# Flamingo block: attention loop in another order, scores by four row groups

### What does this kernel compute?

```python
def _mha(q, k, v, mask, Wq, bq, Wk, bk, Wv, bv, Wo, bo):
    ...
    scores = jnp.einsum('bhqd,bhkd->bhqk', qh, kh) / SCALE
    scores = jnp.where(mask[:, None, :, :], scores, NEG_FILL)
    attn = jax.nn.softmax(scores, axis=-1)
    out = jnp.einsum('bhqk,bhkd->bhqd', attn, vh)
    out = out.transpose(0, 2, 1, 3).reshape(B, -1, D_MODEL)
    return out @ Wo.T + bo
...
x = x + jnp.tanh(g_xattn[0]) * _L0_xattn_ref(_layernorm(x, axis=-1), ctx_1024, ctx_1024, mask_BxSxS2_bf1, ...)
x = x + jnp.tanh(g_ffn[0]) * _L0_ffn_ref(_layernorm(x, axis=-1), ...)   # top 2 of 8 experts, silu(x wg) * (x wu), wd
```

### What was edited?

The scores of a channel half are computed by four matmuls of 32 rows (two heads each), each into a bank of its own, with a compact key array of 160 columns; a host-side permutation of the heads lets one predicated copy over the four banks replace four copies. The transposed probabilities use banks 4, 5 and again 4. The attention steps are in another order on TensorE, VectorE, ScalarE and GpSimd, and the first two tiles stand behind all query projections.

```diff
-S_HEADS = 512 // KP
+RG = 4
+RH = HC // RG
+PR = P // RG
...
-        kbd = old("kbd", [P, B * KC * HC * KP])
+        kbd = old("kbd", [P, B, KC, RH, KP])
...
 # GpSimd
             def attend(t, u):
                 if has(t, 0) and has(t, 2):
                     fill(t, u)
+                if has(t, 4):
+                    scale(t - 4, u)
                 if has(t, 1):
                     subtract(t - 1, 1 - u)
-                if has(t, 4):
-                    scale(t - 4, u)
...
-            add_bias(0, 6)
+            add_bias(0, 12)
             subtract(0, 0)
-            add_bias(6, 10)
             subtract(1, 1)
-            add_bias(10, NT)
+            add_bias(12, NT)
...
 # ScalarE
-                bank, lo, cols = ((3, 0, 512), (4, 4, 512), (5, 8, 256))[n]
+                bank, lo, cols = ((4, 0, 512), (5, 4, 256), (4, 6, 512))[n]
...
                 if has(t, 2):
                     for n in range(3):
                         probs(t - 2, u, n)
-                if has(t, 4):
-                    normalise2(t - 4, u)
-                if has(t, 1):
-                    exps(t - 1, 1 - u)
                 if has(t, 3):
                     out_t(t - 3, 1 - u)
                 if has(t, 4):
+                    normalise2(t - 4, u)
+                    copy_rows(t - 4, u)
+                if has(t, 1):
+                    exps(t - 1, 1 - u)
+                if has(t, 4):
                     route_t(t - 4, u)
-                    copy_rows(t - 4, u)
...
-            exps(0, 0)
             for t in range(NT - 2, NT):
                 transposed(t - 2, t % 2)
                 normalise(t, t % 2)
             transposed(NT - 2, 0)
             transposed(NT - 1, 1)
+            exps(0, 0)
...
 # TensorE
+            def probs_t(t, u, n):
+                if n == 0:
+                    pe.wait_ge(exp_done, t + 1)
                     if has(t, 1):
                         pe.wait_ge(pt_done, 3 * t)
+                if n == 1 and has(t, 2):
+                    pe.wait_ge(x2_done, t - 1)
+                if n == 2:
+                    pe.wait_ge(pt_done, 3 * t + 1)
+                bank, chunks = ((4, (0, 1, 2, 3)), (5, (4, 5)), (4, (6, 7, 8, 9)))[n]
...
             def scores(t, u, b, ranked=None):
                 pe.wait_ge(now_done, t + 1)
-                cut = S_HEADS * KP
-                for c in range(KC):
-                    k0 = b * (KC * HC * KP) + c * HC * KP
-                    pe.matmul(ps[c][:, 0:cut], lhsT=q_now[:, u, c, :], rhs=kbd[:, bass.ds(k0, cut)],
-                              start=True, stop=True)
...
                 for c in range(KC):
-                    k0 = b * (KC * HC * KP) + c * HC * KP
-                    n = HC * KP - cut
-                    mm = pe.matmul(ps[2][:, c * n:(c + 1) * n], lhsT=q_now[:, u, c, :],
-                                   rhs=kbd[:, bass.ds(k0 + cut, n)], start=True, stop=True)
+                    for i in range(RG):
+                        rows = slice(i * PR, (i + 1) * PR)
+                        mm = pe.matmul(ps[i][:, c * RH * KP:(c + 1) * RH * KP], lhsT=q_now[rows, u, c, :],
+                                       rhs=kbd[rows, b, c, :, :].rearrange("p h k -> p (h k)"), start=True, stop=True)
...
             def attend(t, g, r, b_scores, b_values):
                 u = r % 2
                 if has(t, 2):
-                    probs_t(t - 2, u)
+                    probs_t(t - 2, u, 0)
+                    probs_t(t - 2, u, 1)
...
+                if has(t, 2):
+                    probs_t(t - 2, u, 2)
+                if has(t, 3):
+                    out_t(t - 3, 1 - u)
                 if has(t, 0):
                     scores(t, u, b_scores, g - 1 if r == 2 and has(t, 2 * GT) else None)
-                if has(t, 4):
-                    route_t(t - 4, u)
                 if has(t, 3):
-                    out_t(t - 3, 1 - u)
+                    project_o(t - 3, 1 - u)
                 if has(t, 2):
                     if has(t, 3):
                         pe.wait_ge(on_done, t - 2)
                     values(t - 2, u, b_values)
-                if has(t, 3):
-                    project_o(t - 3, 1 - u)
+                if has(t, 4):
+                    route_t(t - 4, u)
...
-            pe.wait_ge(kbd_done, B * KC)
-            attend(0, 0, 0, 0, 0)
             project_q(1, 1, 0, ((2,), (3, 4)))
-            attend(1, 0, 1, 0, 0)
             project_q(2, 0, 1, ((0,), (1,)))
             project_q(2, 1, 1, ((2,), (3, 4)))
             for c in range(KC):
                 project_q(3, c)
+            pe.wait_ge(kbd_done, B * KC)
+            pe.wait_ge(xnt_done, NT)
+            attend(0, 0, 0, 0, 0)
+            attend(1, 0, 1, 0, 0)
...
 # VectorE
-                for c in range(KC):
-                    dve.copy_predicated(s_sb[u][:, c * HC:c * HC + S_HEADS, 0:NK],
...
+                cp = dve.copy_predicated(s_sb[u][:, :, 0:NK].rearrange("p (i h) k -> p i h k", i=RG),
+                                         mask_now[:, u, :].unsqueeze(1).unsqueeze(1).to_broadcast([P, RG, NH // RG, NK]),
+                                         ps_low[:, :, 0:L_COL].rearrange("p i (h k) -> p i h k", k=KP)[:, :, :, 0:NK])
...
+                if has(t, 3):
+                    residual(t - 3, 1 - u)
+                if has(t, 2):
+                    out_n(t - 2, u)
                 if has(t, 0):
                     maxima(t, u)
-                if has(t, 2):
-                    out_n(t - 2, u)
-                if has(t, 3):
-                    residual(t - 3, 1 - u)
...
             for t in range(2):
-                attend(t, 0, t)
                 take_q(t + 1)
                 take_v(t)
             take_q(NG - 1)
             assert n_c[0] == DVE_V
+            for t in range(2):
+                attend(t, 0, t)
```

More of the change, by code:

```diff
@@ L52 @@
 W_MAT = KC * FI
-L_COL = S_HEADS * KP
+L_COL = KC * RH * KP
 V_COLS = 512 // HCH // 16 * 16
@@ L77, in sem @@
             return ctx.enter_context(nc.semaphore(name))
-        ps = [ctx.enter_context(nc.psum_tensor(f"ps{n}", [P, 512], F32)) for n in range(8)]
+        ps_low = ctx.enter_context(nc.psum_tensor("ps_low", [P, RG, 512], F32))
+        ps = [ps_low[:, n, :] for n in range(RG)]
+        ps += [ctx.enter_context(nc.psum_tensor(f"ps{n}", [P, 512], F32)) for n in range(RG, 8)]
         tg = sb("tg", [P, 2])
@@ L124, in moe_block @@
         blk = old("blk", [P, HC])
+        blk2 = old("blk2", [P, RH])
         bm = old("bm", [P, HCH, HC])
@@ L473, in _ @@
             for c in range(KC):
[L474 to L477, removed]
+                pool.tensor_tensor(kbd[:, 1, c, :, :], kt[:, c, KP:2 * KP].unsqueeze(1).to_broadcast([P, RH, KP]),
+                                   blk2[:, :].unsqueeze(2).to_broadcast([P, RH, KP]), ALU.mult).then_inc(kbd_done, 1)
             def fill(t, u):
@@ L900, in project_q @@
                         xn_t((g + 1) * GT + 2 * c + t, t)
[L903 to L907, removed]
+            def probs_t(t, u, n):
+                if n == 0:
+                    pe.wait_ge(exp_done, t + 1)
                     if has(t, 1):
                         pe.wait_ge(pt_done, 3 * t)
-                    for i, j in enumerate(chunks):
-                        mm = pe.transpose(ps[bank][:, i * P:(i + 1) * P], p_sb[u][:, j * P:(j + 1) * P], ident[:, :])
-                    mm.then_inc(pt_ps, 1)
+                if n == 1 and has(t, 2):
[3 more added lines that the diff above has]
+                bank, chunks = ((4, (0, 1, 2, 3)), (5, (4, 5)), (4, (6, 7, 8, 9)))[n]
+                for i, j in enumerate(chunks):
+                    mm = pe.transpose(ps[bank][:, i * P:(i + 1) * P], p_sb[u][:, j * P:(j + 1) * P], ident[:, :])
+                mm.then_inc(pt_ps, 1)
             def out_t(t, u):
@@ L1039, in _ @@
             for t in (NT - 2, NT - 1):
-                probs_t(t, t % 2)
+                probs_t(t, t % 2, 0)
+                probs_t(t, t % 2, 1)
                 if t == NT - 2:
@@ L1044, in _ @@
                     pe.wait_ge(xn2t_done, t - 2)
+                probs_t(t, t % 2, 2)
                 out_t(t - 1, 1 - t % 2)
@@ L1200, in take_k @@
                 for c in range(KC):
-                    dve.tensor_tensor(kbd[:, c * HC * KP:(c + 1) * HC * KP].rearrange("p (h k) -> p h k", h=HC),
-                                      kt[:, c, 0:KP].unsqueeze(1).to_broadcast([P, HC, KP]),
-                                      blk[:, :].unsqueeze(2).to_broadcast([P, HC, KP]), ALU.mult).then_inc(kbd_done, 1)
+                    dve.tensor_tensor(kbd[:, 0, c, :, :], kt[:, c, 0:KP].unsqueeze(1).to_broadcast([P, RH, KP]),
+                                      blk2[:, :].unsqueeze(2).to_broadcast([P, RH, KP]), ALU.mult)\
+                        .then_inc(kbd_done, 1)
             def take_v(b):
@@ L1228, in _ @@
             step(dve.tensor_scalar(bc[:, 0, :], bc[:, 0, :], 0.25, None, ALU.mult))
```

(9 more changed lines are left out.)

### Where does the old version spend its time?

The page is one execution under the profiler, slowest core; times in us unless marked ns, Lnnn a source line. Parts: engine busy times, 40 slices in busy tenths (PEclk is TensorE's granted clock), DMA queues, the critical chain, the costliest instruction groups (busy, mean ns, idle before and its releaser), DMA issues.

```text
span 520.8 us, 11137 instructions
## 1 busy us (share of the span) xinstructions
PE 468.9 (90%) x3340; PEld 431.5 (83%) x3341; DVE 335.6 (64%) x856; ACT 264.8 (51%) x586; POOL 205.2 (39%) x207
## 2 busy tenths in 40 slices
PE   0998989999999488999999999999999999999970
PEld 0565777787888388989999999999999999999960
DVE  4785776785877477458468468469468469454450
ACT  2544576565665464455356456456456356443430
POOL 6396545558777563123033033033133132132033
PEclk9999999999999689999999999999999999999995
DMA  8940000008111525956435435435535531331221
GB/s 276 340 138 1 1 0 2 2 11 321 75 42 53 138 103 138 331 69 178 111 45 172 115 45 169 112 44 169 116 44 169 118 41 12 37 36 20 32 24 16
DMA packets 64129, 50.34 MB, mean 97 GB/s; under 512 B 50304, under 2 KB 58368, under 8 KB 60768
## 3 DMA queue, kind: packets, MB, share of 16 engines
q1 hardware_dynamic: 53872, 22.91, 17.7%
q0 software_dynamic: 7488, 10.35, 10.5%
q10 hardware_dynamic: 2736, 16.68, 9.3%
HBM read 33.82 MB, written 16.62 MB: 97 GB/s over the span
## 4 chain that ended last, share of the span: by engine, by line
PE 47%; DVE 3%; DMA 3%; issue 3%; SPq 3%; POOL 1%; ACT 1%; DVEq 0%; POOLq 0%; ACTq 0%
PE ps L1078 31%; PE ps L1088 14%; PE ps L1101 2%; SPq L361 2%; DVE w_lo L1505 1%; DMA xs_t<-xs 1%; POOL xs L504 1%; DMA xs<-pad_rows 1%; POOL out L589 1%; DMA xs<-big,slot 1%; DVE ht L1484 1%; DMA meta_t<-xs 1%; DVE y L1498 1%; ACT sg L766 0%; ACT xt L757 0%
## 5 line engine op out<-in xcount | busy, mean ns | idle before, releaser
L1078 PE MATMUL ps<-xt,w_hi 128*128 128x282 f32 x1024 | 196.7, 296 | 6.0 <-ACT xt L757 2.2
L589 POOL DMA_INDIRECT out<-y,idx x48 | 74.4, 1551 | 228.5 <-DVE y L1498 220.7
L1078 PEld LDWEIGHTS ps<-xt,w_hi 128*128 128x128 f32 x1024 | 155.2, 191 | 8.6 <-ACT xt L757 3.2
L1088 PE MATMUL ps<-ht,w_hi 128*128 128x282 f32 x512 | 118.9, 293 | 0.8 <-DVE ht L1484 0.8
L1078 PE MATMUL ps<-xt,w_lo 128*128 128x282 f32 x512 | 108.7, 294 | 0.0
L1479 DVE TENSOR_TENSOR hid<-sg,ps 128x282 f32<-128x282 f32 x128 | 57.3, 447 | 65.5 <-ACT sg L766 64.0
L766 ACT ACTIVATE sg<-ps 128x282 f32<-128x282 f32 x128 | 52.0, 407 | 87.3 <-PE ps L1078 85.5
L1088 PEld LDWEIGHTS ps<-ht,w_hi 128*128 128x128 f32 x512 | 88.3, 189 | 1.5 <-DVE ht L1484 1.5
L1484 DVE TENSOR_TENSOR ht<-hid,ht 128x282 fp32r<-128x282 f32 x128 | 57.7, 451 | 38.5 <-ACT ht L770 36.4
L1078 PEld LDWEIGHTS ps<-xt,w_lo 128*128 128x128 f32 x512 | 82.4, 190 | 0.0
L770 ACT CAST ht<-hid 128x282 fp32r<-128x282 f32 x128 | 54.9, 429 | 45.2 <-DVE hid L1479 45.1
(11 more groups left out here) (163 smaller groups left out, 580.7 us busy)
## 6 DMA issues: line engine op xcount, KB each, us to landing
w_raw<-in_wg_t ACTq DMA_DIRECT2D x5, 1024.0 KB, 4.8
w_raw<-in_wu_t ACTq DMA_DIRECT2D x5, 1024.0 KB, 4.8
w_raw<-in_wd_t ACTq DMA_DIRECT2D x5, 1024.0 KB
xs_t<-xs SPq DMA_DIRECT2D x136, 36.0 KB, 2.2
xs<-pad_rows SPq DMA_DIRECT2D x12, 297.0 KB, 8.7
w_raw<-in_wg_t SPq DMA_DIRECT2D x3, 1024.0 KB, 7.4
w_raw<-in_wu_t SPq DMA_DIRECT2D x3, 1024.0 KB, 10.9
w_raw<-in_wd_t SPq DMA_DIRECT2D x3, 1024.0 KB
```

The source lines that it names most:

```text
L589: pool.indirect_dma_start(out_rows, bass.IndirectOffsetOnAxis(ap=idx[0:TC, c:c + 1], axis=0), y[0:TC, c, :], None, bounds_check=NTOK - 1, ...
L1078: mm = pe.matmul(ps[2 * (i % 2) + m][:, 0:TR], lhsT=w[:, m, k * FI + i * P:k * FI + (i + 1) * P], rhs=xt[:, part, k, :], start=(k == 0 and ...
L1088: mm = pe.matmul(ps[4 + c][:, 0:TR], lhsT=w[:, 2, j * D + c * P:j * D + (c + 1) * P], rhs=ht[:, part, j, :], start=(j == 0 and part == 0 a ...
```

### What were the times without the change?

| what | value |
|---|---|
| time, median of 3 runs | 521.29 us (520.26 to 521.98) |
| profiled execution | 522.45 us, its span 520.8 us |
| TensorE busy | 468.9 us (90%) |
| VectorE busy | 335.6 us (64%) |
| ScalarE busy | 264.8 us (51%) |
| GpSimd busy | 205.2 us (39%) |

### Did it help?

Run time went up by 1.5%.

| what | before | after |
|---|---|---|
| time, median of 4 runs each | 521.63 us | 529.71 us (528.55 to 531.21) |
| ratio after / before | | 1.0146 [1.0127, 1.0166] |
| profiled execution, its span | 522.45, 520.8 us | 529.96, 527.5 us |
| mean granted clock of TensorE in the span | 0.974 | 0.951 |
| scores of one tile on TensorE | 2.40 us | 0.83 us |

The kernel is slower by 8.1 us, although its scores are nearly three times as fast. From the page of the profile after: TensorE is less busy and its clock lower.

What follows compares the result with a forecast made beforehand. The prediction took TensorE to bound the attention stage. From 521.3 us it took 6 us off for the tile loop and earlier tiles and added 3 us for the start, written as 518.5 us, range 513.5 to 523.5.

Steps and rivals of the forecast that it cites:

- the term for the loop: Attention tile loop: 7.2 us a tile, an estimate, against 7.74; 9 x 0.55 = 5 us less, 1 us in earlier tiles.
- VectorE and GpSimd have nearly 7 us of work of their own for each tile: Attention loop: listed with the new waits, ahead of the estimate of 7.2 us a tile.
- Scores: Scores of a tile on TensorE: four groups of 32 rows overlap about two, 1.2 us instead of 2.4, gain 1.2.
- the vanished wait for the residual: Attention tile on TensorE: the 0.90 us wait should go, since VectorE now does the residual ahead of the maxima.
- the new wait for the bank used twice: Bank 4 in each attention tile: the last transposes wait for ScalarE's eviction; no separate size given.
- Start: Start of attention: first two tiles' scores, behind the query projections, are exposed; fifth tile's transposes 3 to 4 us later.
- GpSimd's bias rows ahead of the fill: Start of attention: four bias rows, 2.8 us, precede the fill that the third tile's masked copy waits for.
- One to one: Expert stage after the attention: it follows the attention's shift one to one.
- The way to the other side: Exposed start costs 5 us or more and GpSimd or VectorE holds the loop at 7.6 us: about 524; slower 0.24.

### Why was the prediction wrong?

The forecast was 518.5 us, range 513.5 to 523.5, faster with a chance of 0.54; measured was 529.71 us, 1.5% slower. (The sum as written, 521.3 - 6 + 3, gives 518.3.)

**The main cause.** The new VectorE order takes the row maxima last in a tile. GpSimd starts its 2.33 us subtraction of them at once, and it reads SBUF; VectorE goes straight on to the routing, whose small operations take two inputs from SBUF, and the one that is caught waits until the subtraction ends: 2.10 to 2.35 us instead of 0.19 to 0.23, five times, 11.4 us, and none over 0.4 us in the kernel before. The residual, the normalised output and the ranks come late, TensorE waits 0.3 to 1.4 us for each, its granted clock falls towards the half level (0.79 and 0.64 over the 8 us of these stretches, 1.00 before), and two tile steps take 11.0 and 12.5 us where the kernel before took 8.2 and 8.4. With the subtraction replaced by two writes of the same length and every engine's order kept (the probabilities are uniform then), these steps take 7.3 and 7.5 us and the kernel 520.9 us, 8.8 less: as much as the change lost. In the traces 6.1 us of this lie ahead of the last transposes; the rest, behind them, is not shown to come from the collision. In the kernel before, VectorE had between maxima and routing 2.3 us of operations that read PSUM or only one operand from SBUF, and so just avoided it.

**The step that failed** is the term for the loop, "I take 7.2 us a tile", 5 us less over nine tiles and 1 us in the earlier ones. Its argument was "VectorE and GpSimd have nearly 7 us of work of their own for each tile": it took the two as independent (in the trace of before they are busy 6.0 and 5.5 us a tile, not nearly 7) and had no term for one holding up the other. Measured are 8.1 us a tile (94.53 to 167.31 for nine), 3.1 us more over the nine than before instead of 5 less; from the third tile's transposes to the seventh's the gain was 2.5 us (33.3 to 30.8) instead of 1. With GpSimd's read taken away a tile takes 7.17 us: the number was right for a kernel without the collision. The collision could be seen ahead in the trace of before: its subtraction runs from 101.66 to 103.99 us, and the first routing operation with two SBUF inputs starts at 103.93.

**Scores.** Foreseen was an overlap of two row groups, 1.2 us for a tile instead of 2.4, because the second instruction of an f32 product must follow the first. Measured is 0.83 us, 2.9 times as fast: the term was too small by 0.4 us a tile. It had the right sign, and so had the vanished wait for the residual (0.90 us before, none in a plain step) and the new wait for the bank used twice (0.39 us in a plain step, up to 1.2 in others). The Trainium skill, "TensorE: Matmul & The Clock Gate", section "Part 3: Packing small matmuls — row/col tiling", gives a measured 3.07 times for four row groups of 512 columns. The trace comes near it with 2.40 / 0.83 = 2.9, for f32 products of 160 columns.

**Start.** Foreseen were the fifth tile's transposes 3 to 4 us later; measured is +2.9 us (75.90 to 78.77), and +3.8 us for the third tile's (59.96 to 63.78), from which two loop steps win 0.95 back. The size was about right and part of the mechanism wrong. The projections did end earlier, by 4.7 us (41.1, before 45.8; foreseen were some 4). The delay was put down in part to GpSimd's bias rows ahead of the fill; with the fill moved ahead of them the third masked copy came 1.25 us earlier and the third tile's transposes no earlier (64.00). What counts is that TensorE stands idle for 4.49 us until the first exponentials (its first transposes come at 49.05 us, before at 46.86) and then runs near the half level of its clock: 0.54 granted from 49 to 57.2 us, the values in 4.13 us instead of 2.48, the first step in 8.24 us instead of 5.59. With five idle products in that gap the clock was 1.00 and the third tile's transposes came 2.4 us earlier, at 61.58 us. So the clock, of which the forecast had no term, is the larger part of these 3.8 us, and that the size came out about right was in part luck.

**What follows the attention.** "One to one" was not so. The last transposes come 4.4 us late, the first expert matmul 4.6, the end of the span 6.7. The experts start at a lower clock: 0.84 granted from 191 to 199 us; the stretch of before, 4 us earlier, has 1.00. From their first matmul to the end they take 340.8 us, 338.8 before. But two executions of the kernel with writes in place of the subtraction differ there as much (340.9 and 338.2 us), so these 2 us are not shown to come from the change. The profiled executions differ by 7.5 us (522.45 and 529.96), the medians by 8.1; the rest lies outside the span and between runs.

**The way to the other side** that was named, about 524 us with GpSimd or VectorE holding the loop at 7.6 us a tile, had the right engines but as a load, not as a collision; with the collision away neither engine holds the loop at 7.6.

**What stays open.** Moving the choice of the experts into the next step and the placing of their rows behind the masked copy freed the operations in the loop and gave 528.5 us, within the spread of 529.7: the choice then stood ahead of the residual, and of the two long steps one fell to 8.9 us and one stayed at 10.4, at a lower clock. A place for the routing that avoids both was not looked for. Without the collision alone the kernel took 520.87 us, not to be told from before [0.9954, 1.0005]; with the start kept busy besides, 519.25 us, 0.55% under before [0.9925, 0.9964]. That this is about the forecast's 518.5 is luck, as it needed idle products that the change does not have and its probabilities are uniform: no kernel with the right ones was shown to reach it.

### What carries over to other kernels?

When the order of one engine's program changes, redo the pairs, not only the sums: for each long GpSimd instruction that reads SBUF, list what VectorE runs at that time, and keep operations with two SBUF inputs out of it, with PSUM-fed work in their place. A faster stage gains nothing where the engines that feed it become late, and each wait on TensorE can cost twice, once as itself and once at the lower clock behind it. An engine that is to wait a known few microseconds ahead of a loop may be kept busy with idle products: here that was worth 2.4 us at the loop's start, of which the median showed nothing clear while the stalls were there.

### What did the runs show of the hardware that was not expected?

- An operation of 0.19 us pays for the whole of the other engine's instruction: 2.20 us for 32 columns. An operation fed from PSUM went through under the subtraction (`o_n`, 0.42 us, in the kernel before).
- Under GpSimd's write-only instruction a one-input operation of VectorE with 4 columns was held as well: the scaling of `ex` took 0.97 us at 114.03, to the end of the memset at 114.97, and 0.15 us elsewhere. In another execution it took 2.08 us, to the end of both writes. Operations with two SBUF inputs were not held there.
- Sixteen f32 instructions in four row groups overlap better than pairs in order suggested: 0.83 us against 2.40 us for the same 1,280 columns, and 1.44 us at the half clock.
- TensorE's clock fell in single steps elsewhere too: one step took 9.5 us instead of 7.9 in the kernels with the routing moved (87.21 to 96.70) and with the writes (87.25 to 96.72), at a granted clock of 0.82, behind the wait of 1.2 us for the eviction that the step ahead of it, at 1.00, has as well. In another execution of the kernel with the writes the same step (87.06 to 94.94) took 7.9 us at 1.00. What decides it stays open. The times of one kernel, 523.49 to 529.12 us with the busy start, go with the mean granted clock of the run: 0.964 to 0.966 in the four of up to 525.7 us, 0.956 to 0.960 in the five above.
